# Criss-cross attention on one core: values through a ring and memory into whole columns, half-array products

### What does this kernel compute?

```python
q = jnp.einsum('bchw,oc->bohw', x, Wq) + bq[None, :, None, None]
k = jnp.einsum('bchw,oc->bohw', x, Wk) + bk[None, :, None, None]
v = jnp.einsum('bchw,oc->bohw', x, Wv) + bv[None, :, None, None]
e_h = jnp.einsum('bchw,bcgw->bhwg', q, k)          # along the column
e_h = jnp.where(diag, NEG_INF, e_h)
e_w = jnp.einsum('bchw,bchu->bhwu', q, k)          # along the row
att = jax.nn.softmax(jnp.concatenate([e_h, e_w], axis=3), axis=3)
out_h = jnp.einsum('bcgw,bhwg->bchw', v, att[..., :h])
out_w = jnp.einsum('bchu,bhwu->bchw', v, att[..., h:])
return gamma[0] * (out_h + out_w) + x
```

### What was edited?

A value tile now goes into a ring of 16 in SBUF. From there it serves the row application, and it is written to HBM, one line per image row and column parity. The columns of an image are read back as whole tiles (`v_cols`, 64 rows of two columns in the two halves of the partitions), half of the rows after tile 16, the rest after tile 32, instead of pair by pair into a ring. Tiles are made in an order that completes row pairs early, and 14 of the 16 row pairs (each four lines) are applied between value tiles, from tile 13 on. The application uses half arrays: a product contracts 64 partitions with 64 columns, two of them side by side into two PSUM banks, and there are no zero blocks; the copy of the transposed probabilities is one instruction where it was eight, and their low part is VectorE's, where it was GpSimd's. Four of the next image's 16 query and key products go between column pairs, the others after the columns. Column similarities read the keys two adjacent pixels at a time.

```diff
-    RING = 4
-    PITCH = W + 2
-    v_dram = nc.dram_tensor("v_dram", (H, PITCH, 2 * C), F16, kind="Internal").ap()
+    V_RING = 16
+    V_BANKS = 3
+    PT_RING = 4
+    MORE_QK = {9: 0, 11: 1, 13: 2, 15: 3}
+    LOW_AFTER = {10: 1, 13: 3}
+    EARLY_PAIRS = {13 + n: n for n in range(10)} | {24: 10, 25: 11, 28: 12, 29: 13}
+    SET_AT_TILE = {11: 0, 15: 1, 18: 2, 26: 3, 27: 4, 28: 5, 30: 6}
+    SET_AT_PAIR = {15: 7}
+    v_dram = nc.dram_tensor("v_dram", (H, 2, LINE), F16, kind="Internal").ap()
...
-            return ap(part[:, t:t + 1], [(HALF, 2), (1, 2), (W, H)])
...
+                            keys = [ap(part[:, pair:pair + 1], [(HALF, 2), (W, H), (1, 2)])
+                                    for part in (k_high, k_low)]
...
+            def columns(m, first, start, n, signal):
+                for r in (first, first + 1):
+                    for k in range(2):
+                        line = v_dram[r, k]
+                        sp.dma_start(
+                            v_cols[m][64 * k + r:64 * k + 64:4].rearrange("p (o e) c n -> p o (e c n)", o=4)[
+                                :, :, 2 * C * start:2 * C * (start + n)],
+                            bass.AP(line.tensor, line.offset + 2 * C * start,
+                                    [[8 * LINE, H // 4], [HALF // 4 * 2 * C, 4], [1, 2 * C * n]])
+                        ).then_inc(cols_loaded[signal], 16)
...
+                    if v == TILES // 2 - 1:
+                        for stored_part in v_stored:
+                            sp.wait_ge(stored_part, b * 128 + 64)
+                        columns(m, 0, 0, 8, 0)
+                for stored_part in v_stored:
+                    sp.wait_ge(stored_part, b * 128 + 128)
+                columns(m, 2, 0, 4, 0)
+                columns(m, 2, 4, 4, 1)
+                if following:
+                    for i in range(UNITS):
+                        sp.wait_ge(out_mm, b * PAIRS + ROW_PAIRS + 2 * i + 2)
+                        load(b + 1, 1 - m, i)
+                sp.wait_ge(added, b * (2 * PAIRS) + 2 * PAIRS)
+                for c in range(CH):
+                    for q in range(4):
+                        store(b, m, c, q)
...
-                            p_high, p_low = (pt[:, g % 2, part, k] for part in range(2))
-                            pe.matmul(dst, v_high_part, p_high, start=True, stop=False)
-                            pe.matmul(dst, v_high_part, p_low, start=False, stop=False)
-                            last = pe.matmul(dst, v_low_part, p_high, start=False, stop=True)
...
+                        for p_part, v_part in ((0, 0), (1, 0), (0, 1)):
+                            for k in range(2):
+                                line = slice(64 * k, 64 * k + 64)
+                                probabilities = pt[line, g % PT_RING, p_part, P * k4 + 64 * a:P * k4 + 64 * a + 64]
+                                last = pe.matmul(ps[:, out_bank(q) + k, first:first + 64],
+                                                 v[line, c, P * v_part:P * v_part + P], probabilities,
+                                                 start=(p_part == 0 and v_part == 0), stop=(v_part == 1))
...
+                for v in range(TILES):
+                    values(b, v)
+                    if v in SET_AT_TILE:
+                        transposes(b, SET_AT_TILE[v])
+                    if v in EARLY_PAIRS:
+                        apply(b, m, EARLY_PAIRS[v])
+                for q in range(len(EARLY_PAIRS), ROW_PAIRS):
+                    apply(b, m, q)
+                    if q in SET_AT_PAIR:
+                        transposes(b, SET_AT_PAIR[q])
+                for i in range(ROW_PAIRS):
+                    apply(b, m, ROW_PAIRS + i)
+                    if following and i in MORE_QK:
+                        qk_split(b + 1, MORE_QK[i])
```

More of the change, by code:

```diff
@@ L85, in sem, with shared @@
             return ctx.enter_context(nc.semaphore(name))
+        def shared(*tensors):
+            made = []
+            for name, shape, dt in tensors[:-1]:
+                with nc.sbuf_tensor(name, shape, dt) as t:
+                    made.append(t)
+            name, shape, dt = tensors[-1]
+            return made + [sb(name, shape, dt)]
         wv_hi = sb("wv_hi", [P, CH, C], F32R)
@@ L243, in by_row, with rows_of @@
[L243 to L250, removed]
-            return ap(part[:, t:t + 1], [(HALF, 2), (1, 2), (W, H)])
[L254 to L259, removed]
+        def rows_of(m, first, n):
+            return xs[m][:, :, first:first + n, :].rearrange("p c h w -> p c (h w)")
@@ new lines, in qk_rows, with v_rows, unit_of, unit_of_q @@
+        def qk_rows(m, s):
+            return rows_of(m, 4 * s, 4)
+        def v_rows(m, j):
+            return ap(xs[m][:, 0, first_row(2 * j), :], [(PIX, CH), (HALF // 2 * W, 2), (1, P)])
+        def unit_of(part, i):
+            return part[:, U_PIX * i:U_PIX * i + U_PIX]
+        def unit_of_q(part, i):
+            a, first = divmod(8 * i, HALF)
+            return ap(part[:, P * first + W * a:P * first + W * a + 1], [(P, 8), (1, W)])
+        def by_row(part):
+            return part.rearrange("p (h w) -> p h w", w=W)
@@ L269, in pt_bank @@
[L269 to L285, removed]
@@ L305, in split_low, with by_dve @@
[L305 to L324, removed]
-            else:
-                eng.wait_ge(v_mm, b * HALF + 2 * j - 2)
+        def by_dve(s):
+            return s not in POOL_QK
@@ new lines, in criss_cross, with wait_qk_split, wait_v_split @@
+        N_POOL = len(POOL_QK) + SPLITS
+        N_DVE = SPLITS - len(POOL_QK)
+        def wait_qk_split(eng, b, s):
+            eng.wait_ge(hi_split, b * (2 * SPLITS) + s + 1)
+            n = sum(by_dve(s) == by_dve(i) for i in range(s + 1))
+            if by_dve(s):
+                eng.wait_ge(lo_split, b * N_DVE + n)
+            else:
+                eng.wait_ge(lo_split_pool, b * N_POOL + n)
+        def wait_v_split(eng, b, s):
+            eng.wait_ge(hi_split, b * (2 * SPLITS) + SPLITS + s + 1)
+            eng.wait_ge(lo_split_pool, b * N_POOL + len(POOL_QK) + s + 1)
@@ new lines, in wait_qk_slot, with wait_v_slot, qk_low @@
+        def wait_qk_slot(eng, b, s, first):
+            if s >= 4:
+                eng.wait_ge(qk_mm, b * SPLITS + s - 3)
+            elif not first and s < 2:
+                eng.wait_ge(v_mm, b * TILES - 2 + 2 * s)
+            elif not first:
+                eng.wait_ge(pt_mm, b * SETS)
+        def wait_v_slot(eng, b, s):
+            if s < 2:
+                eng.wait_ge(qk_mm, b * SPLITS + SPLITS - 3 + s)
+            else:
+                eng.wait_ge(v_mm, b * TILES + 2 * s - 2)
+        def qk_low(eng, b, m, s, first):
+            hi, lo = qk_slot(s)
+            eng.wait_ge(hi_split, b * (2 * SPLITS) + s + 1)
+            eng.wait_ge(x_loaded[s // 2], b * 16 + 16)
+            wait_qk_slot(eng, b, s, first)
+            eng.tensor_tensor(lo, qk_rows(m, s), hi.bitcast(F32), ALU.subtract).then_inc(
+                lo_split if by_dve(s) else lo_split_pool, 1)
@@ L392, in _ @@
-            if B > 2:
-                with sp.Fori(0, B - 2, 2) as b:
-                    for m in range(2):
-                        image(b + m, m, True)
+            def columns(m, first, start, n, signal):
[8 more added lines that the diff above has]
+                        ).then_inc(cols_loaded[signal], 16)
@@ L396, in _ @@
+            with sp.Fori(0, B - 2, 2) as b:
+                for m in range(2):
+                    image(b + m, m, True)
             image(B - 2, 0, True)
             image(B - 1, 1, False)
-            for c, q in [(c, q) for c in range(2) for q in range(4)]:
-                sp.wait_ge(stored[c][q], 16 * B + 16)
-            for c in range(2, CH):
-                sp.wait_ge(stored[c][0], 64 * B + 16)
+            for c in range(CH):
+                for q in range(4):
+                    sp.wait_ge(stored[c][q], 16 * B + 16)
@@ L436, in image, with qk_split @@
-            def image(b, m):
-                for s in range(SPLITS):
-                    if s % 2 == 0 and s >= 4:
-                        pe.wait_ge(qk_lo, b * UNITS + s // 2 - 1)
-                    split_ready(b, s)
-                    dst = ps[:, QK_BANK + s // 2 % 2, 256 * (s % 2):256 * (s % 2) + 256]
-                    hi, lo = slot("hi", s), slot("lo", s)
-                    products(dst, [(wqk_hi[:, c], wqk_lo[:, c], hi[:, :, c], lo[:, :, c])
-                                   for c in range(CH)]).then_inc(qk_mm, 1)
-                    if s == 0:
-                        v_tiles(b, 0, EARLY)
+            def qk_split(b, s):
+                if s >= 4 and s % 2 == 0:
+                    pe.wait_ge(qk_lo, b * UNITS + s // 2 - 1)
+                wait_qk_split(pe, b, s)
+                hi, lo = qk_slot(s)
+                dst = ps[:, QK_BANK + s // 2 % 2, S_PIX * (s % 2):S_PIX * (s % 2) + S_PIX]
```

(188 more changed lines are left out.)

559 lines of the change are left out of this document (192 added, 367 removed).

### What does the profiler show before the change?

The page is one execution under the profiler, slowest core; times in us unless marked ns, Lnnn a source line. Parts: engine busy times, 40 slices in busy tenths (PEclk is TensorE's granted clock), DMA queues, the critical chain, the costliest instruction groups (busy, mean ns, idle before and its releaser), DMA issues.

```text
span 3635.1 us, 67569 instructions
## 1 busy us (share of the span) xinstructions
PE 3124.2 (86%) x24064; PEld 2678.0 (74%) x24064; DVE 2283.0 (63%) x2648; ACT 1952.8 (54%) x3347; POOL 1407.7 (39%) x903
## 2 busy tenths in 40 slices
PE   6988989898897988979879798897978979789796
PEld 5777777777777777777767777787777877778776
DVE  5566665766657656576565765657556575565755
ACT  4645556455564555645456454565545645456453
POOL 4434344333344333443334433344333443344432
PEclk9999999999999999999999999999999999999998
DMA  4392653927539275392743927448283482835736
GB/s 142 82 267 88 169 187 86 294 61 183 178 84 290 58 182 177 91 287 62 191 166 91 284 61 209 146 121 256 70 211 132 126 252 70 228 121 134 238 76 203
DMA packets 514379, 577.63 MB, mean 159 GB/s; under 512 B 37344, under 2 KB 431072, under 8 KB 514016
## 3 DMA queue, kind: packets, MB, share of 16 engines
q1 hardware_dynamic: 493536, 539.36, 51.4%
q10 hardware_dynamic: 20480, 33.57, 3.4%
HBM read 270.80 MB, written 268.44 MB: 148 GB/s over the span
## 4 chain that ended last, share of the span: by engine, by line
PE 64%; issue 9%; DMA 9%; DVE 6%; ACT 4%; POOL 4%; ACTq 2%; SPq 1%; DVEq 0%; POOLq 0%
PE ps L413 14%; PE ps L414 14%; PE ps L415 14%; DMA v_ring<-v_dram 8%; PE ps L467 6%; PE ps L468 5%; PE ps L517 4%; PE ps L519 4%; PE ps L518 4%; POOL split_lo L311 3%; DVE xs L756 2%; ACT split_hi L539 2%; ACTq L546 2%; DVE split_lo L311 1%; DVE more_lo L311 1%
## 5 line engine op out<-in xcount | busy, mean ns | idle before, releaser
L311 POOL TENSOR_TENSOR split_lo<-xs,split_hi 128x1024 fp32r<-128x1024 f32 x288 | 743.6, 2584 | 1227.7 <-ACT split_hi L539 958.3
L413 PE MATMUL ps<-wv_hi,split_hi 128*128 128x512 f32 x2048 | 829.2, 405 | 104.4 <-POOL split_lo L311 104.4
L706 DVE SCALAR_TENSOR_TENSOR v_rows<-ps,v_mul,v_rows 128x512 f16<-128x512 f32 x512 | 376.6, 748 | 723.9 <-ACT v_rows L598 721.9
L415 PE MATMUL ps<-wv_hi,split_lo 128*128 128x512 f32 x2048 | 825.9, 403 | 0.0
L414 PE MATMUL ps<-wv_lo,split_hi 128*128 128x512 f32 x2048 | 823.3, 402 | 0.0
L598 ACT ACTIVATE v_rows<-ps,v_mul 128x512 f16<-128x512 f32 x512 | 346.0, 682 | 543.6 <-PE ps L415 542.3
L539 ACT ACTIVATE split_hi<-xs 128x1024 fp32r<-128x1024 f32 x368 | 385.7, 1052 | 387.3 <-PE ps L415 296.0
L413 PEld LDWEIGHTS ps<-wv_hi,split_hi 128*128 128x128 f32 x2048 | 396.1, 193 | 211.9 <-issue 106.2
L517 PE MATMUL ps<-pt,v_ring 128*128 128x128 f16 x2048 | 383.2, 229 | 193.3 <-DMA v_ring<-v_dram 171.3
L766 DVE SCALAR_TENSOR_TENSOR xs<-ps,out_mul,xs 128x512 f32<-128x512 f32 x512 | 369.2, 775 | 256.6 <-PE ps L519 256.1
L414 PEld LDWEIGHTS ps<-wv_lo,split_hi 128*128 128x128 f32 x2048 | 395.6, 193 | 95.6
(11 more groups left out here) (91 smaller groups left out, 6220.8 us busy)
## 6 DMA issues: line engine op xcount, KB each, us to landing
xs<-x_dram SPq DMA_DIRECT2D x256, 512.0 KB, 8.4
v_dram<-v_rows SPq DMA_DIRECT2D x1024, 128.0 KB, 2.4
v_ring<-v_dram SPq DMA_DIRECT2D x512, 256.0 KB, 6.4
out_dram<-xs SPq DMA_DIRECT2D x256, 512.0 KB, 6.5
k_high<-k_high ACTq DMA_DIRECT2D x128, 128.0 KB, 2.6
k_low<-k_low ACTq DMA_DIRECT2D x128, 128.0 KB, 3.0
wv_t_sb<-wv_t_dram SPq DMA_DIRECT2D x1, 1024.0 KB, 6.8
wv_sb<-wv_dram SPq DMA_DIRECT2D x1, 1024.0 KB, 9.5
```

The source lines that it names most:

```text
L311: eng.tensor_tensor(by_row(slot("lo", s)), x_tiles(m, rows_of(s)), by_row(slot("hi", s)).bitcast(F32), ALU.subtract).then_inc(lo_split_poo ...
L413: pe.matmul(dst, lh, rh, start=(c == 0), stop=False)
L415: last = pe.matmul(dst, ll, rh, start=False, stop=(c == CH - 1))
L706: dve.scalar_tensor_tensor(out=v_tile(m, t)[:, :, P:2 * P], in0=v_bank(t), scalar=v_mul[:, 0:1], in1=v_tile(m, t)[:, :, 0:P], op0=ALU.mult ...
```

### What were the times without the change?

| | before |
|---|---|
| median of 3 runs | 3631.11 us |
| the profiled execution, its own time | 3636.92 us |
| its span in the trace | 3635.1 us |
| mean granted TensorE clock | 0.96 of full |
| PE busy | 3124.2 us (86%) |
| VectorE (DVE) busy | 2283.0 us (63%) |
| ScalarE (ACT) busy | 1952.8 us (54%) |
| GpSimd (POOL) busy | 1407.7 us (39%) |
| HBM read, written | 270.80 MB, 268.44 MB |

### Did it help?

The kernel now needs 8.1% more time.

The changed kernel takes 3930.91 us, the median of 4 runs (3929.03 to 3940.09), against 3637.5 us of the kernel before on the same chip: a ratio of 1.081, 95% interval 1.0765 to 1.0855. Slower by 293 us, some 18 us an image.

A forecast was written before the change was run, and what follows sets the result against it. It took TensorE to bound value products and column similarities, VectorE the row stage, DMA the column start, splitting engines queries and keys. Gains summed to 18 us an image, 288 us off 3631: 3345 us, 8 in 10 between 3190 and 3520.

The forecast's parts named there:

- Row pairs beside the values: Value stage: 14 of 16 row pairs move beside the value products; 24 us become 10 to 20, gain 6 us an image.
- The wait for columns: Start of column stage: half the columns already there, 2 MB more takes 8 us; gain 6 us an image.
- Columns at VectorE's pace: Column stage: runs at VectorE's 32 x 0.775 = 25 us, so half arrays bring little; gain 1 us an image.
- Four query and key products brought forward: Column stage: four of 16 query and key products go into it; gain 3 us an image.
- Keys in adjacent pairs: Column similarities: reading keys in adjacent pairs may shorten 64 products of 270 ns; gain 2 us of a possible 9.
- The way to the other side that was named: Row and column application: half-array products do not overlap, each costing a full one; about 3900 us; slower given 0.12.

### Why was the prediction wrong?

The main cause. The kernel was forecast at 3345 us, 18 us an image faster; it took 3930.91 us against 3637.5, 18 us an image slower. Before, a row stage of 24.0 us stood between the last value product and the first column product, and in that time the values went to HBM and the first columns came back. The change moved 14 of 16 row pairs ahead of the last value tile. The trip stayed: from the last value product to the first column product are still 16.9 us, 2.5 with row pairs and 14.4 with nothing. So the move saved 24.6 - 16.9 = 7.7 us an image there, and its 14 pairs cost 17 us in the value stage, which grew by 26.8 us in all. With the second half of the column read taken from lines already written and issued beside the value products, so that nothing waits for the trip, and all else as changed, the kernel took 3668.26 us in place of 3930.91: 263 of the 293 us lost. With six of the 14 pairs put back behind the values, eight left beside them, it took 3819.87 us. The bare trip is not all, though: even without it the kernel was 1% slower than before (3668.26 us, ratio 1.01), so nothing is left of the 288 us forecast as gain: the value stage stays 26.6 us an image longer, the similarities 3.8 and the wait 1.6, against 21.5 us less of rows and 7.9 us less of columns.

Point by point:

- **Row pairs beside the values, a gain of 6 us forecast.** The forecast set a stage of 24 us against 10 to 20 us of TensorE time plus 3 for the last two pairs. The pairs cost 14 x 1.22 = 17 us, within that (from value product to value product takes 1.44 us on average with a pair between them and 0.23 at the median without; the run that put six pairs back says 1.2 us too). But the value stage grew by 26.8 us. Two of the 32 value tiles were made before among the queries and keys, and now stand in the value stage, 5.6 us by the rate of 12 products in 2.8 us; five more sets of probabilities are transposed there, 5 x 0.44 = 2.2 us; some 2 us are left that were not assigned. Tiles and sets were left out of the sum. With 21.5 us of rows gone, the term is a loss of 5 us, not a gain of 6.
- **The wait for columns, a gain of 6 us forecast.** This is the step that failed most. The forecast took an old wait of 15 us (12 us an image by the trace), put 8 us of read in its place, and did not ask what the row stage had been hiding. Half of the columns were indeed there early. For the other half it takes 1.5 us to bring the last tile out of PSUM, 0.51 us to issue its write, 2.45 us to land it, 1.75 us for three of the four issues of the read and 10.34 us of read, and two row pairs cover 2.5 us of it. The wait just before the columns went from 0.6 to 14.4 us; wait and column stage together went from 39.0 to 49.5 us, a loss of 10.5.
- **Columns at VectorE's pace, 25 us, a gain of 1 us.** The stage takes 35.1 us. It comes to that pace only with everything else out of it: 29.9 us without the query and key products in it, 25.5 us with the next image's loads and VectorE's splits held back as well. The pace was right and the neighbours were forgotten. The stage became 3.3 us shorter.
- **Four query and key products brought forward, a gain of 3 us.** The stage behind the columns is 40.8 us long before and after, and 41.2 us with all 16 products behind the columns, so TensorE's work does not set it; it waits there 12 us an image for VectorE's copies of queries and keys out of PSUM (190.2 us in all, 136.1 with all 16 products there). Leaving the four where they were made the kernel 76 us faster, 3854.83 us: among the columns they had cost 5 us an image. In the chain of one image the store of the finished image, GpSimd's reordering of the queries and the next split stand in that stage, one behind the other (7.43, 0.64 and 2.29 us of its 40):

```profile
1253.49 7.43 DMA out_dram<-xs
1261.66 0.64 POOL q_cols L782
1262.29 2.29 POOL split_lo L280
```

- **Keys in adjacent pairs, a gain of 2 us.** Nothing: a column similarity is busy 465 ns on average, 466 before, and one starts every 280 ns in both traces; a row similarity, which reads its keys in long contiguous pieces, starts every 120 ns (medians). Two adjacent pixels at a time bought none of the difference. The similarity stage is 3.7 us longer instead, 2.4 us of it TensorE's longer wait for ScalarE's first copy out of PSUM (50.6 us in 16 images, 12.6 before); why ScalarE is later there was not tried, and the rest stays open.
- **The way to the other side that was named, half arrays that do not overlap, at 3900 us.** The time came out near that by chance and for another reason. Added up again, its own terms (40 + 3 us against 18 for the rows, 46 against 25 for the columns) make some 46 us an image and not 35, so about 4080 us. And the half arrays do overlap: the usual interval between two value products with a pair between them is 1.13 us with 48 half-array products and 1.55 us with 24 full ones, so that a pair takes 0.90 and 1.32 us beyond the 0.23 of a value product (medians, at full clock). With full arrays put back the kernel took 3909.85 us, 0.5% less: overlap or not, it is not where the time went.

The similarities (+3.7), the value stage (+26.8), the rows (-21.5), the wait (+13.8) and the columns (-3.3) make 19.5 us an image, as the mean of images 2 to 14; the spans of the two traces differ by 292 us, 18.3 an image, the last two images losing less.

### What carries over to other kernels?

Before work is moved off a stage, ask which transfer that work was covering: taking a stage away from beside a write-and-read-back through HBM saves only what it lasts beyond the trip, and here 16.9 of 24.6 us were the trip's. A stage that the profile gives to one engine (value products, TensorE never idle) is the wrong place to move that engine's work to, and work moved forward in a queue that runs in order delays what stands behind it. Keep enough independent work to place behind the last write, and test the bare trip by reading data that is already there.

### What did the runs show of the hardware that was not expected?

Half-array products double the instructions (12288 column products in place of 6144 with full arrays), and the queue that fetches them carried 306 packets, 5.01 MB, in place of 210 packets, 3.44 MB, both in the trace with full arrays and in the one before. TensorE's weight loads in one column stage of the changed kernel (start us, length us, engine, line, count, idle before):

```profile
1208.93 5.15 PEld L448 LDWEIGHTS ps<-pt,v_cols 64*128 64x128 f16 x192 [14.16 <-issue]
1218.98 3.39 PEld L448 LDWEIGHTS ps<-pt,v_cols 64*128 64x128 f16 x126 [4.89 <-issue]
1222.64 2.66 PEld L448 LDWEIGHTS ps<-pt,v_cols 64*128 64x128 f16 x126 [0.28 <-issue]
1228.61 0.99 PEld L448 LDWEIGHTS ps<-pt,v_cols 64*128 64x128 f16 x36 [3.31 <-issue]
```

Runs of 126 loads, each with its product, end in gaps of up to 4.89 us that no semaphore explains, 252 instructions apart; a packet of that queue holds 16.4 KB (5.01 MB / 306). The Trainium skill says in "Runtime: NRT & Kernel Launch", section "Instruction fetch mechanics", that instructions come in blocks of 16 KiB, 256 of them, and that crossing a block is mostly hidden. The trace agrees with the block (16.4 KB a packet, gaps after 252 instructions); if the gaps are late blocks, that it is mostly hidden does not hold in this stage, where TensorE stood 144.3 us in 16 images for nothing that the profile shows. That the gap is a late block is read from the spacing and from the gaps' end with full arrays, which also halve the products; a run that only delays a fetch was not made. Loads of data on the same DMA engines are not the whole cause: with none of the next image's loads in the column stage 122.5 us were left.

The Trainium skill gives in "TensorEngine Tiling (Array Packing)", section "Overview", up to twice the speed for a contraction of 64 or less. At full clock the usual pair beside the values falls from 1.32 us with full arrays to 0.90 us, 1.5 times; by the mean cost of a pair there, which has the gaps in it, from 1.32 to 1.22 us, 1.1 times.
